# Three small copies per step moved from VectorE to GpSimd in a Mamba block

**Profile.** The page is one execution under the profiler, slowest core; times in us unless marked ns, Lnnn a source line. Parts: engine busy times, 40 slices in busy tenths (PEclk is TensorE's granted clock), DMA queues, the critical chain, the costliest instruction groups (busy, mean ns, idle before and its releaser), DMA issues. The chain is left out here.

```text
span 1673.9 us, 30795 instructions
## 1 busy us (share of the span) xinstructions
PE 1422.4 (85%) x10236; PEld 1146.1 (68%) x10236; DVE 1262.5 (75%) x2402; ACT 818.7 (49%) x2054; POOL 956.1 (57%) x677
## 2 busy tenths in 40 slices
PE   1689888989896898989888989887998499999994
PEld 0567666767675677767666767766777388888884
DVE  5688897889789878878887899789887255555553
ACT  4546545555564555546545555654545333333330
POOL 4167567847774786577467757864767313323212
PEclk7689899999997999999899999998999699999997
DMA  7233222322332233223232423322332501111110
GB/s 229 82 101 102 73 92 88 117 81 89 116 108 70 89 103 100 83 89 116 76 101 76 127 70 101 114 89 70 92 99 64 183 26 51 57 50 56 50 32 26
DMA packets 82780, 148.10 MB, mean 88 GB/s; under 512 B 9400, under 2 KB 47032, under 8 KB 82624
## 3 DMA queue, kind: packets, MB, share of 16 engines
q1 hardware_dynamic: 82624, 146.17, 27.8%
HBM read 131.44 MB, written 13.66 MB: 87 GB/s over the span
## 5 line engine op out<-in xcount | busy, mean ns | idle before, releaser
L352 POOL TENSOR_TENSOR dec<-dec,g_s 128x512 f32<-128x512 f32 x256 | 323.1, 1284 | 362.3 <-DVE w_end L729 362.0
L854 PE MATMUL pj<-h_hi,w_hi 128*128 128x512 f32 x512 | 238.8, 466 | 99.1 <-DVE xc L635 99.0
L498 ACT ACTIVATE xw<-xdt,w_end 128x64 f32<-128x64 f32 x1024 | 257.7, 335 | 119.6 <-DVE w_end L729 112.6
L726 DVE TENSOR_TENSOR_SCAN dec<-a_bc,inj 128x512 f32<-128x512 f32 x256 | 297.6, 1203 | 20.5 <-issue 7.4
L635 DVE SCALAR_TENSOR_TENSOR xc<-pj,cw,xc 128x509 f32<-128x509 f32 (+2 forms) x384 | 257.2, 737 | 0.0
L996 PE MATMUL oa<-w_o,yb 128*128 128x256 f32 x1024 | 232.4, 380 | 0.0
L854 PE MATMUL pj<-h_lo,w_hi 128*128 128x512 f32 x512 | 217.8, 425 | 0.0
L854 PE MATMUL pj<-h_hi,w_lo 128*128 128x512 f32 x512 | 217.3, 424 | 0.0
L996 PEld LDWEIGHTS oa<-w_o,yb 128*128 128x128 f32 x1024 | 193.6, 190 | 28.6 <-issue 0.2
L854 PEld LDWEIGHTS pj<-h_hi,w_hi 128*128 128x128 f32 x512 | 107.2, 209 | 132.4 <-DVE xc L635 114.8
L367 POOL TENSOR_TENSOR yb<-yb,xc 128x512 f32<-128x512 f32 x128 | 164.1, 1282 | 32.3 <-DVE xc L736 32.2
(11 more groups left out here) (190 smaller groups left out, 2696.6 us busy)
## 6 DMA issues: line engine op xcount, KB each, us to landing
a_bc<-decay_scratch SPq DMA_DIRECT2D x128, 512.0 KB, 3.7
p_bc<-product_scratch SPq DMA_DIRECT2D x128, 256.0 KB, 3.9
dec<-w_in SPq DMA_DIRECT2D x17, 256.0 KB, 4.0
xt<-x SPq DMA_DIRECT2D x8, 512.0 KB, 4.7
h_scratch<-xt SPq DMA_DIRECT2D x8, 512.0 KB, 5.1
o_scratch<-o_acc SPq DMA_DIRECT2D x8, 512.0 KB, 5.6
x<-o_scratch SPq DMA_DIRECT2D x8, 512.0 KB, 3.9
hb<-h_scratch SPq DMA_DIRECT2D x8, 512.0 KB, 4.8
```

Of the source, the lines that this page charges most:

```text
L352: pool.tensor_tensor(d, d, g_s[:, m.q, :], ALU.mult).then_inc(s["m_done"], 1)
L498: last = act.activation(xw[:, c, h * HD:(h + 1) * HD], xdt[:, m.buf, c, h * HD:(h + 1) * HD], ACT.Copy, scale=w_end[:, m.buf, c, h:h + 1])
L726: dve.tensor_tensor_scan(dec[:, m.buf, h, :], a_bc[:, h, :], inj[:, :], 0.0, ALU.mult, ALU.add).then_inc(s["scan_done"], 1)
L854: last = pe.matmul(bank[:, :], w[:, kk, cols], h[:, q, kk, :], start=first, stop=(kk == KH - 1 and w is w_lo))
```

**Timings so far.**

| | before |
|---|---|
| median of 3 runs | 1676.47 us (1674.57 to 1678.93) |
| the profiled execution's own time, span | 1675.66 us, 1673.9 us |
| granted TensorE clock, mean | 0.928 |
| TensorE matmul busy | 1422.4 us (85%) |
| VectorE busy | 1262.5 us (75%) |
| GpSimd busy | 956.1 us (57%) |
| ScalarE busy | 818.7 us (49%) |

**Computes.**

```python
h = layernorm(x) * (1 + ca) + sa
xz = rmsnorm(h, ln1_w) @ in_proj_w.T              # z, x, B, C, dt
xBC = silu(causal_conv4(xBC) + conv_b)
dt = softplus(dt_proj + dt_bias);  A = -exp(A_log)
def step(s, t):                                   # for each token
    s = exp(A * dt_t) * s + dt_t * x_t * B_t      # 32 x 64 x 64 states
    return s, einsum('hps,s->hp', s, C_t) + D * x_t
y = rmsnorm(y * silu(z), mnorm_w) @ out_proj_w.T
# then x + y, the MLP, x + ga * (..), and the ternary layer with cb, sb, gb
```

**Change tried.** The copies to `w_end` (two per step) and to `p_end` (one per step) leave VectorE's queue and go into GpSimd's. Each `w_end` copy stands right ahead of the pair of in-place multiplications that overwrite the columns, and waits for the pair's scans, and for ScalarE's reads of that buffer two steps earlier; the multiplications wait for the copy as before. The `p_end` copy stands at the head of `scaled_c`, behind the second gate.

```diff
--- before.py
+++ after.py
@@ -347,12 +347,22 @@
 
                 def decay_matrix(h):
                     if h % 2 == 0:
+                        if old:
+                            wait_apart(pool, s["xw_done"], 2 * (k - 2) + 2)
+                        wait_apart(pool, s["scan_done"], 4 * (k - 1) + h + 2)
+                        pool.tensor_copy(w_end[:, m.buf, :, h:h + 2],
+                                         dec[:, m.buf, h:h + 2, CH - 1::CH].rearrange("p h c -> p c h")
+                                         ).then_inc(s["wend_done"], 1)
                         wait_apart(pool, s["wend_done"], 2 * (k - 1) + h // 2 + 1)
                     d = dec[:, m.buf, h, :]
                     pool.tensor_tensor(d, d, g_s[:, m.q, :], ALU.mult).then_inc(s["m_done"], 1)
 
                 def scaled_c():
                     wait_apart(pool, s["p_loaded"], 32 * k)
+                    if old:
+                        wait_apart(pool, s["chain_done"], k - 1)
+                        wait_apart(pool, s["p_loaded"], 32 * k)
+                    pool.tensor_copy(p_end[:, :, :], p_bc[:, :, CH - 1::CH]).then_inc(s["pend_done"], 1)
                     pool.wait_ge(s["bc_ready"], 2 * m.i + 2)
                     if out:
                         wait_apart(pool, s["y_ready"], 2 * (k - 3) + 2)
@@ -725,11 +735,6 @@
                     for h in (2 * pair, 2 * pair + 1):
                         dve.tensor_tensor_scan(dec[:, m.buf, h, :], a_bc[:, h, :], inj[:, :], 0.0, ALU.mult, ALU.add
                                                ).then_inc(s["scan_done"], 1)
-                    dve.wait_ge(s["scan_done"], 4 * (k - 1) + 2 * pair + 2)
-                    dve.tensor_copy(w_end[:, m.buf, :, 2 * pair:2 * pair + 2],
-                                    dec[:, m.buf, 2 * pair:2 * pair + 2, CH - 1::CH].rearrange("p h c -> p c h")
-                                    ).then_inc(s["wend_done"], 1)
-
                 def skip(t):
                     dve.wait_ge(s["y_ready"], 2 * (k - 2) + t + 1)
                     ch = TPS * o.st + t
@@ -746,12 +751,6 @@
                         dt_s[:, m.q, 2 * n:2 * n + 2, HPS * m.st:HPS * (m.st + 1)].unsqueeze(3
                             ).broadcast_to([P, 2, HPS, HD]),
                         ALU.mult).then_inc(s["xdt_done"], 1)
-
-                def ends_of_products():
-                    wait_apart(dve, s["p_loaded"], 32 * k)
-                    if old:
-                        dve.wait_ge(s["chain_done"], k - 1)
-                    dve.tensor_copy(p_end[:, :, :], p_bc[:, :, CH - 1::CH]).then_inc(s["pend_done"], 1)
 
                 def chain_states():
                     l0 = links(m)
@@ -803,7 +802,6 @@
                     decays(at.i)
                 if mid:
                     scans(1)
-                    ends_of_products()
                 if old:
                     skip(1)
                 if mid:
```

**Estimate beforehand.** The prediction took the ring through scans, copy, weighing, second tile and taps, not VectorE's load, to set the step; 32 x 0.2 + 32 x 0.07, about 8.6 us, gave 1685 us, 1674 to 1702 in 8 of 10 cases.

**Outcome.** New time over old: 1.0085, so slower.

The changed kernel takes 1690.77 us (median of 4 runs, 1687.45 to 1694.24), 14.4 us more than the 1676.37 us of the kernel before in the same comparison: a ratio of 1.0085, 95% interval [1.006, 1.011]. The profiled execution has a span of 1692.0 us and a mean granted TensorE clock of 0.919.

A forecast was written before the change was run, and what follows sets the result against it.

The forecast's parts named there:

- That VectorE's load does not set the step: First phase, 64 steps: time saved by taking three copies from VectorE mostly vanishes in its 1.36 us idling per step.
- The other side of the forecast: If VectorE's order sets most steps, second scans start 0.2 us earlier: 13 us, 1663 us; over 0.3% faster: chance 0.13.
- Steps in which GpSimd waits for the scans: The half of the steps where GpSimd idles until VectorE's scans end: 0.05 to 0.1 us more, summed as 32 x 0.07.
- Steps in which GpSimd is late: The half where GpSimd's copy starts only when its gate ends, the weighing behind it: some 0.2 us more, 32 x 0.2.
- GpSimd's wait for its own result: At the copy ahead of the first pair, GpSimd waiting for its own copy moves the gate by perhaps another 0.08 us.
- one way from the copy to the taps: The ring through ScalarE's first weighing and second convolution tile to VectorE's taps sets the step; GpSimd's copy adds time there.
- The products' ends: Their copy on GpSimd comes behind the second gate, microseconds before it is needed, and costs nothing.
- The sum: Over 64 steps, 32 x 0.2 + 32 x 0.07, about 8.6 us slower; chance of slower 0.58.

**Why the prediction was right in its direction and short in size.**

**The main cause.** A step of the mixer is a ring: VectorE's second pair of scans, the copy of the decays' last columns, ScalarE's first weighing `xw`, its start of the second convolution tile, VectorE's taps. The copy behind the second pair of scans lies in this ring, and GpSimd finishes it later than VectorE did: the weighing starts 0.36 us behind the scans instead of 0.24, or, where GpSimd is late, 0.17 us behind its gate (the product `yb` ahead of the copy in its queue) instead of 0.07. With that copy alone on GpSimd the kernel took 1689.75 us against 1677.0 us. Over the 32 steps that ran at the full clock (granted clock 1.00) in the profiles of both kernels and of the two with a part of the change, the changed kernel is 5.3 us longer than the kernel before, the kernel with that copy alone 5.0 us longer, and the kernel with the other two copies alone 0.3 us shorter; so GpSimd's added load is not the cause. With the two paths cut by which the copy reaches the convolution both kernels took the same time (1691.1 and 1691.6 us); the cuts are that ScalarE starts the second tile ahead of its weighings and that VectorE's halo add is left out.

**That VectorE's load does not set the step**, from which the prediction expected no gain, was right for most steps. VectorE lost 26 us of busy time, and its wait for ScalarE's second tile rose from 31.1 to 46.5 us in the same 24 cases. The other side of the forecast, 13 us gained from scans that start 0.2 us earlier, did not come: where GpSimd is late the scans do start earlier, but GpSimd's gate, which the copy now follows, does not. It was not right everywhere. In the first block of the first and of the last batch, VectorE's instruction `ms` of 4 columns was held by GpSimd's product for 1.29 and 1.08 us before and took 0.17 us after, and the second scans were done 1.1 and 1.0 us sooner in the step; this gain stayed unseen, since GpSimd's power (below) used it up.

**Steps in which GpSimd waits for the scans** were put at 0.05 to 0.1 us and lost 0.11 to 0.14 us. VectorE's copy began 0.04 us after its own scan, GpSimd's begins 0.13 us after it and takes 0.195 instead of 0.17 us; the weighing starts 0.36 us behind the scans instead of 0.24.

**Steps in which GpSimd is late** were put at 0.2 us, in 32 of 64 steps. By the start and end times in the trace before, GpSimd's row was the later one ahead of 25 of the 64 second copies. Such steps lost 0.19 to 0.26 us in the second block of a batch and 0.35 to 0.40 us in the first, at the full clock, except the first step of the first block, which lost 0.12 to 0.13 us in three batches. Both copies count there: in one such step of the second block the first copy alone cost 0.10 us, the second alone 0.09 us, both together 0.20 us. The prediction put a part of it, 0.08 us, down to the first copy and GpSimd's wait for its own result. That wait added nothing: GpSimd's products begin 0.15 us after its own copy (copy done at 711.85 us, products at 712.00), and before the change they began 0.15 us after VectorE's (719.08 and 719.23 us). What is added is the later start and the longer copy. The Trainium skill, page "GPSIMD Engine Reference", section "Instruction dispatch", says that consecutive instructions there are no barrier between its cores and asks for a wait on the semaphore where one reads partitions that a different core wrote in the one before; no run here left the wait out. In the first block the second step of a batch loses its 0.36 us with both paths to the convolution cut as well; by which way stays open.

**The term that was missed** is the power of 1.02 us (`r`, 4 columns) which GpSimd runs between the first gate and the second copy in one slot of eight. As long as VectorE copied, the weighing did not stand behind it; now it starts 1.17 us behind the gate. In the first blocks of two batches the step with the power grew by 1.34 and 1.43 us, and 0.80 of the 1.34 us came back when the power was moved. In the first blocks of the other two it kept its length to 0.03 us, and with the power moved it was 0.9 and 1.0 us shorter than before the change. With the power moved behind the second gate the changed kernel took 1687.6 us, about 3 us less than without (the intervals overlap), while the same move left the kernel before at 1676.8 us. The trace before showed the power in its place; the sum took one step for all.

**The path was only half of it.** The prediction knew one way from the copy to the taps, through ScalarE's weighing and second tile. In the second block of each batch there is a longer one, GpSimd's own row: copy, products, gate, and then VectorE's halo add, which puts the carry-over of the block before on the first 3 columns of a tile and is held until the gate ends (0.15 us at its shortest, 0.83 us median before, 0.92 us after). The Trainium skill, page "SBUF — State Buffer", section "Who interferes with whom", says that a VectorE instruction with two SBUF inputs contends with a GpSimd instruction that reads SBUF, and that the later one blocks in full; this trace agrees, with 1.15 us for an add of 3 columns that ended with GpSimd's gate. That this way sets those steps is read from the traces; the runs cut both ways together, and none cut this one alone.

**The products' ends** were said to cost nothing, and in the changed kernel they cost next to nothing: in three steps a halo add ended with their copy and took 0.21 to 0.22 us, where 0.15 us is the shortest. It is not harmless in every order, though: with the second copy alone back on VectorE the kernel took 1687.2 us, and 8.7 of the 13.7 us that its profile is longer by came in three steps, in which the copy of the ends got in front of a halo add, and this add was then held through the 2.36 us of GpSimd's next product, the scaled C.

**The sum.** 8.6 us were forecast, 14.4 us measured. The sum lacked the power, took the steps of the first block in which GpSimd is late at about half of what they lost, and those in which GpSimd waits at 0.07 instead of 0.12 us. That 1690.8 us lies in the range of 1674 to 1702 us is owed to the width of the range, since neither the power nor the second path was in it. The 34 steps that ran at the full clock in both profiles give 0.22 us per step, which over 63 steps would be 13.8 us; 2.8 of their 7.5 us lie in the two steps with the power that grew, so this agreement with 14.4 us is in part luck. What the steps with a dip of the granted clock contribute can't be told from one pair of profiles: the two cut kernels differ by 18 us in such steps alone, with medians 0.5 us apart. So the 8.0 us that these steps show in the profiles of the two kernels are not put down to a cause.

**What to carry to other kernels.**

Ask of a small instruction not how busy its engine is but who waits for it, and then what stands ahead of it in the new engine's queue in every slot, not just in a typical one: a queue in order makes the next engine wait for all of it. Moving work off a busy engine buys nothing where that engine's next act is to wait. And compare steps, not only totals: at the full clock, differences of a few hundredths of a us per step can be read from the start times of one instruction, while whole runs of one kernel scatter by several us (1672.5 to 1680.4 us for the kernel before).

**What the runs showed of the hardware that was not expected.**

With the second copy back on VectorE, two VectorE adds of 3 columns met a GpSimd copy of 0.20 us that had begun 0.03 us earlier. The first ended with the copy, at 962.35 us. The second is recorded from 962.27 us, GpSimd's next instruction (2.36 us) from 962.29 us, when the copy had not yet ended; it was not let in between the two and ended with that instruction, at 964.67 us. In the changed kernel an add held through one gate got through as the gate ended.

A VectorE instruction of 4 columns with one tensor as input took 0.17 us by itself and 1.29 us where GpSimd's product of 512 columns had begun 0.04 us before it. So a few columns on VectorE can cost as much as the GpSimd instruction that they meet.
